# Summing row blocks 3 and 7 of M during the first ten prefix tiles, and four smaller moves in the order of loads and tensor work

## The edit

- Prefix sums: for the first ten tiles (TS) TensorE sums row blocks 3 and 7 in banks 0 and 1 instead of row block 0. ScalarE copies these partial sums to PX. Behind tile 11, row block 0 of the first twelve tiles is summed in the same banks, then tile by tile as before. The second pass over row blocks 3 and 7 covers tiles 10 to 23 alone, and VectorE adds PX to it where copies on VectorE and ScalarE stood.
- The transposes of row block 3 go behind the first TP product, which takes blocks 3 and 7 of its sum last.
- The first two chunks of x are loaded once Wv has landed (before: once four tiles were ready). Wv is asked for after tile 17's scale (before: after tile 20's and a wait for a pair of tiles), Wk and the biases after the last tile's (before: after tile 22's). The statistics and scales of the two chunks move behind z.
- `xT(0)` goes from behind product 4 to behind product 5 of TP. In the second chunk `xT` goes ahead of the second half of Q.
- The load of w1's rest is started one iteration earlier in SyncE's program, ahead of one store of s.
- The last unit of 256 columns is split into two of 128.

```diff
 NPT = PRE // 128
 NPP = NPT // 2
+TS = 10
 NSL = 8
...
 NGF = 4
-UN = [(q, 0, 512) for q in range(2 * NC - 1)] + [(2 * NC - 1, 0, 256), (2 * NC - 1, 256, 256)]
-UG = [0, 8, 16, 24, 33]
+UN = [(q, 0, 512) for q in range(2 * NC - 1)] + [(2 * NC - 1, b0, w) for b0, w in
+                                                 ((0, 256), (256, 128), (384, 128))]
+UG = [0, 8, 16, 24, 34]
...
     zS = sstg[0]
     mB = As
+    PX = AB[:, 0:1540].bitcast(F32)
...
         e.wait_ge(a_xh, 4)
+        e.wait_ge(l_wv, 16)
         x_chunk(0)
...
                 e.wait_ge(a_xn, i + 2)
                 x_chunk(i + 3)
-            if i == NC:
+            if i == NC - 1:
                 e.wait_ge(p_q, 2 * NC)
                 e.wait_ge(l_w1c, 16 * 6)
                 e.dma_start(out=W3[:, :], in_=w1b[:, :]).then_inc(l_w1r, 16)
+            if i == NC:
                 e.wait_ge(p_g, 2 * NC)
...
             e.tensor_scalar(biA[:, j:j + 1], mvp[:, 2 * j:2 * j + 1], -1.0, scA[:, j:j + 1],
                             ALU.mult, ALU.mult).then_inc(g_xs, 1)
-            if j == NPT - 4:
-                e.wait_ge(l_xp[-2], 16)
+        for j in range(NPT):
+            scale(j)
+            if j == NPT - 7:
                 e.dma_start(out=W3[:, 0:8192], in_=Wv[:, :]).then_inc(l_wv, 16)
-            if j == NPT - 2:
-                e.dma_start(out=HB[:, 8192:10240], in_=bkv[:, :]).then_inc(l_bkv, 16)
-                e.dma_start(out=W3[:, 8192:16384], in_=Wk[:, :]).then_inc(l_wk, 16)
+        e.dma_start(out=HB[:, 8192:10240], in_=bkv[:, :]).then_inc(l_bkv, 16)
+        e.dma_start(out=W3[:, 8192:16384], in_=Wk[:, :]).then_inc(l_wk, 16)
         e.wait_ge(a_xh, 16)
         e.memset(Sbd, 0.0).then_inc(g_ms, 1)
         e.wait_ge(g_ms, 1)
         e.wait_ge(p_m, 8)
-        e.wait_ge(d_pe, 4)
-        e.wait_ge(a_pe, 6)
+        e.wait_ge(d_pe, 6)
+        e.wait_ge(a_pe, 4)
         e.tensor_copy(mB.rearrange("p (d n) -> p d n", n=128),
...
         e.dma_start(out=WGO[:, 8192:16384], in_=Wo[:, :]).then_inc(l_wo, 16)
         e.dma_start(out=boS, in_=bob[:, :]).then_inc(l_bo, 16)
+        scale(NPT)
+        scale(NPT + 1)
         e.wait_ge(p_tp, 8)
...
             after_step()
             v.bn_aggr(mvp[:, 2 * j:2 * j + 2], bnst[:, 12 * k:12 * k + 12]).then_inc(d_ve, 1)
+        for j in range(NPT):
+            stats(j)
             if j == 0:
...
         v.tensor_copy(mcol[:, 6:7], bank[4][:, 510:511]).then_inc(d_pe, 1)
         v.wait_ge(p_m, 8)
-        v.tensor_copy(MS(3, 384, 320), bank[0][:, 0:320]).then_inc(d_pe, 1)
+        v.wait_ge(a_px, 2)
+        v.tensor_tensor(MS(7, 896, 128), bank[1][:, 321:449], PX[:, 641:769], ALU.add)
+        v.tensor_tensor(MS(3, 704, 320), bank[1][:, 0:320], PX[:, 320:640], ALU.add
+                        ).then_inc(d_pe, 1)
+        v.tensor_tensor(mcol[:, 3:4], bank[1][:, 320:321], PX[:, 640:641], ALU.add)
+        v.tensor_tensor(mcol[:, 7:8], bank[1][:, 449:450], PX[:, 769:770], ALU.add)
+        v.tensor_tensor(MS(3, 384, 320), bank[0][:, 0:320], PX[:, 0:320], ALU.add
+                        ).then_inc(d_pe, 1)
         v.wait_ge(p_tr, 1)
...
         v.wait_ge(p_tr, 7)
         v.tensor_copy(MS3[:, 4:8, 384:512],
-                      bank[4].bitcast(BF16)[:, 0:512].rearrange("p (b n) -> p b n", n=128)
+                      bank[2].bitcast(BF16)[:, 0:512].rearrange("p (b n) -> p b n", n=128)
                       ).then_inc(d_pe, 1)
         v.wait_ge(l_bkv, 16)
         v.tensor_scalar(bkd, bkd, cS[:, C_KD:C_KD + 1], None, ALU.mult).then_inc(d_bk, 1)
-        v.wait_ge(a_pe, 6)
+        v.wait_ge(a_pe, 4)
         for n in range(NDM):
             at = 7 - n
             v.wait_ge(p_tp, n + 1)
-            v.scalar_tensor_tensor(TP[at], bvB, mcol[:, at:at + 1], [pR, psc][n % 2][:, :],
+            v.scalar_tensor_tensor(TP[at], bvB, mcol[:, at:at + 1], [psc, pR][n % 2][:, :],
                                    ALU.mult, ALU.add).then_inc(d_tp, 1)
...
                         zS[:, 512 * ns:512 * ns + 512], bvB[:, 512 * ns:512 * ns + 512],
                         cS[:, C_SUM:C_SUM + 1], bank[ns], ALU.mult, ALU.add).then_inc(d_zs, 1)
+                stats(NPT)
+                stats(NPT + 1)
...
                          AF.Identity, bias=biA[:, j:j + 1], scale=scA[:, j:j + 1]
                          ).then_inc(a_xh, 1)
+            if j == TS + 1:
+                a.wait_ge(p_x, 1)
+                a.copy(PX[:, 0:320], bank[0][:, 0:320]).then_inc(a_px, 1)
+                a.copy(PX[:, 320:770], bank[1][:, 0:450]).then_inc(a_px, 1)
         a.wait_ge(p_m, 1)
...
         a.copy(mcol[:, 2:3], bank[5][:, 388:389])
         a.copy(MS(2, 636, 388), bank[5][:, 0:388]).then_inc(a_pe, 1)
-        a.wait_ge(p_m, 8)
-        a.copy(MS(3, 704, 320), bank[1][:, 0:320]).then_inc(a_pe, 1)
-        a.copy(mcol[:, 3:4], bank[1][:, 320:321])
-        a.copy(mcol[:, 7:8], bank[1][:, 449:450])
-        a.copy(MS(7, 896, 128), bank[1][:, 321:449]).then_inc(a_pe, 1)
         a.wait_ge(p_tr, 2)
...
             if o >= 0:
                 asT(o, slot(i, U_AT))
+            else:
+                xT(i + 1)
             Q(i, 1)
-            if i + 1 < NC:
+            if o >= 0 and i + 1 < NC:
                 xT(i + 1)
...
         for k in range(20):
             mm(bank[0], zz[:, 0:128], zz[:, :], True, True)
+        def row0(j, s0, s1):
+            mm(bank[0], XH(j, 0, 128), XH(j, 0, 512), s0, s1)
+            return mm(bank[1], XH(j, 0, 128), XH(j, 512, 512), s0, s1)
+        def rows37(j, s0, s1):
+            mm(bank[0][:, 0:320], XH(j, 384, 128), XH(j, 384, 320), s0, s1)
+            mm(bank[1][:, 0:321], XH(j, 384, 128), XH(j, 704, 321), s0, s1)
+            return mm(bank[1][:, 321:450], XH(j, 896, 128), XH(j, 896, 129), False, s1)
         t.wait_ge(d_cb, 1)
...
             s0, s1 = j == 0, j == NPT - 1
-            mm(bank[0], XH(j, 0, 128), XH(j, 0, 512), s0, s1)
-            k1 = mm(bank[1], XH(j, 0, 128), XH(j, 512, 512), s0, s1)
+            if j < TS:
+                i = rows37(j, s0, j == TS - 1)
+                if j == TS - 1:
+                    i.then_inc(p_x, 1)
+            elif j > TS + 1:
+                k1 = row0(j, False, s1)
             mm(bank[2][:, 0:448], XH(j, 128, 128), XH(j, 128, 448), s0, s1)
...
             k6 = mm(bank[4][:, 380:511], XH(j, 768, 128), XH(j, 894, 131), False, s1)
             k7 = mm(bank[5][:, 0:389], XH(j, 256, 128), XH(j, 636, 389), s0, s1)
+            if j == TS + 1:
+                t.wait_ge(a_px, 2)
+                for jj in range(TS + 2):
+                    row0(jj, jj == 0, False)
             if s1:
...
             i.then_inc(p_tr, 1)
         t.wait_ge(d_pe, 1)
         t.wait_ge(a_pe, 1)
-        for j in range(NPT):
-            s0, s1 = j == 0, j == NPT - 1
-            mm(bank[0][:, 0:320], XH(j, 384, 128), XH(j, 384, 320), s0, s1)
-            mm(bank[1][:, 0:321], XH(j, 384, 128), XH(j, 704, 321), s0, s1)
-            i = mm(bank[1][:, 321:450], XH(j, 896, 128), XH(j, 896, 129), False, s1)
+        for j in range(TS, NPT):
+            i = rows37(j, j == TS, j == NPT - 1)
         i.then_inc(p_m, 1)
...
         turn(5, 3, 3)
         turn(6, 3, 5)
-        t.wait_ge(l_wv, 16)
-        t.wait_ge(d_pe, 5)
-        t.wait_ge(a_pe, 6)
-        turn(3, 4, 0)
...
             at = 7 - n
             if n == 0:
-                t.wait_ge(d_pe, 6)
-                t.wait_ge(a_pe, 8)
+                t.wait_ge(l_wv, 16)
             if n == 1:
                 t.wait_ge(d_pe, 8)
-                t.wait_ge(a_pe, 9)
+                turn(3, 2, 0)
+                t.wait_ge(a_pe, 7)
             if n >= 2:
                 t.wait_ge(d_tp, n - 1)
-            for bt in range(NDM):
+            if n == 4:
+                t.wait_ge(d_pe, 9)
+            for bt in ((0, 1, 2, 4, 5, 6, 3, 7) if n == 0 else range(NDM)):
+                if n == 0 and bt == 3:
+                    t.wait_ge(d_pe, 5)
                 for ns in range(2):
-                    i = mm([pR, psc][n % 2][:, 512 * ns:512 * ns + 512],
+                    i = mm([psc, pR][n % 2][:, 512 * ns:512 * ns + 512],
                            MS(bt, 128 * at, 128), Wv_(bt, 512 * ns, 512),
...
             if n == 1:
                 z()
-            if n == 4:
+            if n == 5:
                 xT(0)
...
                 t.wait_ge(d_g, 2 * i)
                 asT(o, slot(i, U_AT))
+            else:
+                xT(i + 1)
             Q(i, 1)
-            if i + 1 < NC:
+            if o >= 0 and i + 1 < NC:
                 xT(i + 1)
...
```

More of the change, by code:

```diff
@@ L204, in build_nc @@
     l_out = [SEM("out0_stored"), SEM("out1_stored")]
+    p_x = SEM("m37_begun")
     p_m = SEM("m_summed")
@@ L231, in build_nc @@
     a_xh = SEM("prefix_tiles")
+    a_px = SEM("m37_kept")
     a_pe = SEM("act_prefix_evicted")
@@ L304, in sp_prog, with scale @@
         e.wait_ge(l_out[0], 16 * NC)
-        e.wait_ge(l_out[1], 16 * (NC + 1))
+        e.wait_ge(l_out[1], 16 * (NC + 2))
     def pool_prog(e):
```

(4 more changed lines are left out.)

## The program it belongs to

```python
xn = layernorm(x)                                  # x: 2 x 8192 x 1024
Q, K, V = heads(xn @ Wq + bq), heads(xn @ Wk + bk), heads(xn @ Wv + bv)   # 16 heads of 64
scores = einsum('bhsd,bhtd->bhst', Q, K) / sqrt(64)
mask = where(i >= j, 0.99 ** (i - j), 0)
retained = einsum('bhst,bhtd->bhsd', scores * mask, V)   # back to b, s, 1024
normed = (retained - mu) * rsqrt(var + 1e-5) * gamma + beta
s = normed * sigmoid(xn @ Wg + bg) @ Wo + bo
g = silu(gelu(xn @ w1 + b1) @ w2 + b2)             # 1024 -> 4096 -> 1024
return x + s * g
```

## Baseline

| | |
|---|---|
| time, 3 runs | 888.8 us (888.3 to 889.92) |
| the profiled execution's own time / its span | 887.07 us / 885.5 us |
| spans of the 8 cores | 881.9 to 885.5 us |
| granted TensorE clock, mean of each core | 0.997 to 1.0 |
| busy: PE, DVE, ACT, POOL | 867.1, 388.2, 301.0, 162.6 us |
| DMA in 20 to 30 us | 99% of 16 engines, 329 GB/s |
| DMA in 60 to 100 us | 95 to 105%, 158 to 196 GB/s |

### Profiler output for the unedited kernel

One profiled execution on the slowest core, in us unless ns is written; L12 is line 12 of the kernel. 1 busy time (PEld: TensorE's weight loads), 2 busy tenths in 40 slices (PEclk: granted clock), 3 DMA queues, 4 the chain that ended last, 5 costly groups with the idle time before them and its releaser, 6 DMA issues.

```text
span 885.5 us, 15943 instructions; the slowest of 8 cores (881.9 to 885.5 us)
## 1 busy us (share of the span) xinstructions
PE 867.1 (98%) x5888; PEld 459.8 (52%) x5888; DVE 388.2 (44%) x747; ACT 301.0 (34%) x492; POOL 162.6 (18%) x155
## 2 busy tenths in 40 slices
PE   7899999999999999999999999999999999999997
PEld 3464565666666666666444444444444444444444
DVE  5753468677777677776700144001440014300144
ACT  4641144444444444444534101332013320133100
POOL 3541022344333344443410000000000000000000
PEclk9999999999999999999999999999999999999999
DMA  8989999554555444333689133101331013310133
GB/s 258 325 153 184 190 217 152 106 110 101 109 111 112 100 97 96 74 72 73 201 296 309 39 107 107 36 1 37 107 107 36 1 36 108 108 35 1 37 107 96
DMA packets 24988, 100.80 MB, mean 114 GB/s; under 512 B 2768, under 2 KB 3024, under 8 KB 20688
## 3 DMA queue, kind: packets, MB, share of 16 engines
q1 hardware_dynamic: 21600, 69.89, 24.9%
q0 software_dynamic: 3312, 29.89, 21.0%
HBM read 110.78 MB, written 31.46 MB: 161 GB/s over the span
## 4 chain that ended last, share of the span: by engine, by line
PE 89%; DMA 6%; POOL 1%; issue 1%; SPq 1%; DVE 1%; ACT 1%; POOLq 0%; DVEq 0%; ACTq 0%
PE ring L791 55%; PE psc L791 17%; PE pR L791 15%; DMA EB<-cxp 3%; DMA WW<-w1b 3%; PE ring L866 1%; PE ring L943 1%; PE ring L991 1%; SPq L248 1%; POOL scA L316 1%; POOL AB L370 0%; POOL rs L313 0%; SPq L251 0%; DVE bnst L423 0%; POOL biA L319 0%
## 5 line engine op out<-in xcount | busy, mean ns | idle before, releaser
L791 PE MATMUL ring<-xnT,WW 128*128 128x128 bf16 (+1 forms) x1792 | 228.8, 288 | 2.5 <-DMA WW<-w1b 1.5
L791 PEld LDWEIGHTS ring<-xnT,WW 128*128 128x128 bf16 x1792 | 134.2, 98 | 97.2 <-issue 3.1
L791 PE MATMUL ring<-WW,xnT 128*128 128x512 bf16 x768 | 173.8, 379 | 1.4 <-ACT xnT L634 1.4
L609 DVE TENSOR_TENSOR EB<-psc,EB 128x512 f32<-128x512 f32 (+1 forms) x17 | 11.5, 676 | 282.1 <-PE psc L791 282.1
L692 ACT ACTIVATE CHB<-ring,CHB 128x512 bf16<-128x512 f32 x128 | 87.8, 687 | 129.2 <-PE ring L791 129.2
L791 PEld LDWEIGHTS ring<-WW,xnT 128*128 128x128 bf16 x768 | 73.0, 98 | 86.0 <-issue 1.7
L785 ACT ACTIVATE EB<-EB 128x512 f32<-128x512 f32 (+1 forms) x33 | 20.4, 618 | 203.7 <-DVE EB L609 203.7
L643 ACT ACTIVATE AB<-ring,CHB 128x128 bf16<-128x128 f32 x128 | 36.5, 368 | 86.6 <-PE ring L791 86.5
L791 PE MATMUL ring<-WW,EB 128*128 128x512 bf16 x272 | 61.5, 379 | 0.0
L791 PE MATMUL psc<-WW,CHB 128*128 128x512 bf16 (+1 forms) x272 | 59.8, 373 | 0.0
L791 PE MATMUL psc<-AB,CHB 128*128 128x512 bf16 (+1 forms) x272 | 59.8, 373 | 0.0
(11 more groups left out here) (146 smaller groups left out, 951.0 us busy)
## 6 DMA issues: line engine op xcount, KB each, us to landing
CHB<-xseg SPq DMA_DIRECT2D x16, 512.0 KB, 5.2
w2b<-w POOLq DMA_DIRECT2D x8, 1024.0 KB, 10.8
EB<-xseg SPq DMA_DIRECT2D x32, 256.0 KB, 3.5
EB<-s_scr SPq DMA_DIRECT2D x32, 256.0 KB, 3.6
out<-EB SPq DMA_DIRECT2D x31, 256.0 KB, 2.1
w1b<-w POOLq DMA_DIRECT2D x6, 1024.0 KB, 11.7
WW<-w1b SPq DMA_DIRECT2D x1, 6144.0 KB, 24.1
xnT<-cxp SPq DMA_DIRECT2D x4, 1024.0 KB, 32.1
```

The lines of the kernel that those rows point to most:

```text
L609: v.tensor_tensor(z, bank[4 + u % 4][:, 0:w], b2S[:, c0:c0 + w], ALU.add).then_inc(d_z, 1)
L791: return t.matmul(o, l, r, start=start, stop=stop, skip_group_check=True)
```

## Expected

TensorE was taken to bound nearly everything, so only its waits were recoverable: 1 us idle time, 1.6 us transfers and waits of 0.8, 1.4 and 1.5 sum to 6.3 us, less about 1.3, giving 883.8 us (880.5 to 888.0).

## Timing with the edit

Run time went up by 1.1%.

The changed kernel takes 898.55 us (897.99 to 899.55, 4 runs) against 888.71 us: 1.0113 of the time before, 95% interval 1.0098 to 1.0128. It is slower by about 10 us. The forecast was 883.8 us. Executions in a slower state of the chip (one of four of the run with x late and its statistics later, one of ten of the run with x in one transfer) are left out of all times given here.

What follows compares the result with a forecast made beforehand.

Steps and rivals of the forecast that it cites:

- strongest way to a slower time: Early x chunks: x starting after Wv blocks VectorE in statistics, holds TP's evictions, stalls TensorE; some 8 us, 891 us; slower 0.07.
- 1 MB out of the stream frees 3.2 us; I count half: Prefix stage: taking x from a 325 GB/s stream frees 3.2 us; 1.6 us counted, as only what precedes tile 11 helps.
- Work moved ahead fills idle time, about 1 us: Prefix sums: ten tiles' row 3 and 7 work moves ahead; gain is idle time behind the row 0 burst, about 1 us.
- Three more waits should go: 0.8, 1.4 and 1.5 us: TensorE's waits ahead of the first TP product (0.8), for second-chunk xnT (1.4) and for w1's rest (1.5 us) should go.
- The end stays about the same: Last units: two 128-wide chains one behind the other on VectorE gain nearly nothing.
- two prefix terms: Prefix stage: about 1 us from idle time behind the burst and 1.6 us from x's 1 MB leaving the stream.
- 1.3 us taken off for shifts: Whole kernel: about 1.3 us deducted from the summed gains, for shifts that later waits absorb.

## Looking back

### Why the prediction was wrong

**The main cause.** The change starts the first two chunks of x (1 MB) only when Wv has landed, at 61 us, beside the weight stream, and puts their statistics on VectorE between z and the evictions of TP's products 2 to 7. The second chunk landed 33.7 us later, at 95 us; VectorE, which works in order, stood before it and evicted only at 96.6 us a product that was ready at 80.9; TensorE, with both product buffers full, stood 13.8 us and then began the next product at half the clock (6.19 against 3.62 us). With x started early again and nothing else altered the kernel took 884.58 us instead of 898.55. With x as late as before but its statistics moved behind later evictions it took 883.7 us. So the late transfer costs nothing once the statistics stand further back, and the new place of the statistics costs nothing with x early; together they cost 14 to 15 us. Late x with the statistics in their old place, ahead of the evictions of M, was not run.

**The step that failed: the chance and price of that way.** The sum that gives 883.8 us counts nothing for this wait. The prediction named this very chain as its strongest way to a slower time, priced it at some 8 us (891 us in all) and gave slower a chance of 0.07. The mechanism is the one that came; on the slowest core it cost 16.4 us, 13.8 of waiting and 2.6 at the lower clock, which the price left out. The rows did not allow so small a chance. The 19.2 us that it quoted for a chunk is a median; in the trace before, the six chunks loaded up to 140 us took 12.1 to 30.9 us, the two longest being the first two, then loaded behind the prefix tiles. In that trace the scale of tile 17, behind which Wv was now to be asked for, ended near 43 us, and Wv took 18.2 us to land, so x could not start before some 61 us. 61 + 19.2 is 80 us for the first chunk alone, and the second stands behind it in the same queue; the 13.8 us that it came later were not counted. In the changed kernel VectorE reaches the statistics near 78 us, and TensorE needs the next eviction near 84 us.

**"1 MB out of the stream frees 3.2 us; I count half."** Nothing came of it that shows. With x early the kernel took 884.58 us, with x late and its statistics later 883.7, each within the other's interval. The term took x to delay the prefix tiles up to tile 11. But in the trace before, x was started at 18.2 us, behind all prefix loads in the same queue, and landed 30.0 to 30.9 us later, near 49 us. ScalarE started to write tile 10 at 30.5 us before and after the change (mean of the eight cores), so the last tiles ahead of the burst came no sooner.

**"Work moved ahead fills idle time, about 1 us."** No gain shows: with x early and the sums in their old order the kernel took 883.43 us, in the new order 884.58. The idle time behind the burst did go, as forecast: 1.4 us of waits at tiles 12, 14 and 23 on core 0. What the prediction left out is that work was also taken from the ten tiles that wait for transfers. Each row 3 and 7 step is 254 columns shorter than a row 0 step; ten of them are about 1.1 us, an estimate from the second pass (8.10 us for 24 steps of 770 columns). Those tiles' waits grew from 6.0 to 6.9 us, and tile 10 waited 0.3 us more. All in all TensorE's wait for tiles was 7.3 us before and 7.2 us after, and the transposes began 0.1 us earlier (65.40 against 65.51). The 3.3 us taken off the second pass (8.10 to 4.79 us) came back in the burst behind tile 11.

**"Three more waits should go: 0.8, 1.4 and 1.5 us."** Right: they are those ahead of the first TP product, for the second chunk's xnT and for w1's rest. All three are missing from the list of TensorE's waits, and the starts moved by 1.0 us up to the second TP product, by 1.6 between the first and the third chunk's K and by 1.6 at w1's rest. These are one trace against another; none was put back alone.

**"The end stays about the same."** Nearly: from the last matmul's end to the last VectorE operation's end it is 2.0 us instead of 2.4, and the span ends 2.0 us after that instead of 2.1.

With x early, and so without the stall, the kernel takes 884.6 us, 0.8 us from the forecast. That nearness is luck: the two prefix terms, 2.6 us of its sum, do not show, and the 1.3 us taken off for shifts make up for half of them. The three waits alone are 3.7 us.

### What to carry to other kernels

Before an in-order engine is given a wait for a transfer, compare the landing of the last piece (start, plus all that stands ahead in its queue, beside the streams then running) with the time at which the next thing behind that wait is needed; a median of one piece is not that landing. Work moved away from a stage that waits for data can come back there as longer waits (here 0.9 of about 1.1 us). Before the bytes of a transfer are counted as freed, look at what stands behind it in its queue: x stood last, and without it tile 10 came no sooner (30.5 us in both). A wait of the busiest engine can cost more than its length, since its clock falls meanwhile (here 2.6 us on top of 13.8).

### What the runs showed of the hardware

- Two queues on the same 16 DMA engines did not share by bytes. In the changed kernel, in 62 to 97 us, the casting weight loads' 396 packets took 91.2% of 16 x 35 us, 1.29 us each, the plain loads' 288 packets 0.23 us each (11.6%). From 66 to 86 us the two queues moved 199 and 201 packets, but 3.00 and 0.76 MB. The 128 rows of a chunk make 8 for each engine; one turn each of both queues is 1.5 us, and the second chunk came 13.8 us after the first, 1.7 us for each of 8 rows. With rows of 8 KB, half as many, the megabyte took 21.8 us instead of 33.7, and from 66 to 78 us the queues moved 97 and 99 packets (core 3). "DMA: Bandwidth & Descriptors" of the Trainium skill (Queues, rings and completion order) says that an engine goes round its queues packet by packet; these counts and the two landings agree. Not explained: both landings are some 8 us longer than 1.5 to 1.7 us for each packet gives. Part of it lies ahead of the first packets: x was started at 61.0 us, and from 62 to 66 us the weight loads moved 74 packets and the plain loads one.
- TensorE waited for nothing that the profile shows in the middle of the same group of 32 matmuls (Q of the third chunk, before its last 17): 1.0 us before the change, 2.4 and 0.2 us on two cores with x early. Its cause was not tested.
